# The first router pass of each expert stage moved into the stage before it; a re-cut front stage; no engine loops

### What does this kernel compute?

```python
x = x + 0.5 * _L0_ffn_ref(_layernorm(x), ...)
x = x + _L0_attn_ref(_layernorm(x), ...)
x = x + 0.5 * _L0_ffn_ref(_layernorm(x), ...)
x = x + 0.5 * _L1_ffn_ref(_layernorm(x), ...)
x = x + _L1_attn_ref(_layernorm(x), ...)
x = x + 0.5 * _L1_ffn_ref(_layernorm(x), ...)

def _L1_ffn_ref(x, ...):                      # E = 32 experts, K = 8
    logits = x @ Wr + br
    top_v, top_i = top_k(sigmoid(logits), K)
    top_w = top_v / (sum(top_v) + 1e-09)
    w_full = scatter(top_w at top_i)          # tokens x 32
    shared = (silu(x @ Wg_s + bg_s) * (x @ Wu_s + bu_s)) @ Wd_s + bd_s
    gate = silu(einsum('th,ehi->eti', x, Wg) + bg)
    up = einsum('th,ehi->eti', x, Wu) + bu
    down = einsum('eti,eih->eth', gate * up, Wd) + bd
    return shared + einsum('te,eth->th', w_full, down)
```

### Which lines change?

The router's pieces become functions of a global super number. For super 0 of each expert stage they run inside `ffn0` or `attention(1)`, along with the store and spread of its weights; the expert stage starts at its second step. The first rows' normalised tokens for it go to `z`, written by GpSimd. In the front, the statistics of incoming and outgoing rows are interleaved and written to `moments` directly, with semaphores in place of drains; the second normalisation moves from VectorE to ScalarE as scale and shift, the shift made by GpSimd; the router part lags one step more. All `Fori` loops are unrolled.

```diff
+        first_tiles = z[:].rearrange("p h (t c) -> p (h t) c", t=TPB)
...
+        def spread_weights(sp, g):
+            n, par = g % SUPERS, g % 2
+            sp.wait_ge(s_wT32, g + 1)
+            sp.dma_start(w_dram[n], wT[:, par, :]).then_inc(s_wst[par], 16)
+            sp.wait_ge(s_wst[par], (g // 2 + 1) * 16)
+            rows_of = w_dram[n].rearrange("(k e) t -> e k t", e=2)
+            for q in range(4):
+                wait(sp, s_gw, (g - 2) * PAIRS + 4 * q + 4)
+                for e in range(2):
+                    sp.dma_start(w_wide[64 * e:64 * e + 64, par, 4 * q:4 * q + 4, :],
+                                 rows_of[e, 4 * q:4 * q + 4, :].partition_broadcast(INTER))\
+                        .then_inc(s_wide[par][q], 16)
...
+            route = (wide_low, dve_logits, dve_best, dve_strike, dve_sums, dve_inverse, dve_weights)
             with nc.Block() as block:
                 @block.vector
                 def _(dve):
@@ ffn0 @@
                     for b in range(BATCH):
                         if b + 2 < BATCH:
                             apply_ln(dve, b + 2, b % 2, ln0 + b + 2)
-                        if b == BATCH - 1:
-                            first_wide(dve, 0, st0 + 2, ln0 + BATCH)
                         update_step(dve, b, b % 2)
-                    wide_low(dve, 0, 0, 0)
+                        if b >= 6 and b - 6 < len(route):
+                            route[b - 6](dve, 0)
...
+                    for b in range(2, BATCH):
                         product_step(pe, b, b % 2)
-                    wide_transposes(pe, 0, 0, 0)
+                        if b + 2 < BATCH:
+                            transpose_step(pe, b + 2, b % 2)
+                        if b == 5:
+                            wide_transposes(pe, 0, first_tiles)
+                        if b == 7:
+                            pe_logits(pe, 0)
+                        if b == 14:
+                            pe_weights(pe, 0)
...
+                    for b in range(2, BATCH):
+                        copy_step(act, b, b % 2)
+                        if b == 6:
+                            wide_high(act, 0)
+                        if b == 8:
+                            act_affinities(act, 0)
+                        if b == 15:
+                            act_weights(act, 0)
...
+                    for b in range(BATCH):
+                        rstds(pool, b * TPB, TPB, b + st0, b % 2)
+                        if b == 2:
+                            pool.wait_ge(s_rstd, st0 + 2)
+                            apply_wide(pool, nc.gpsimd, 0, first_tiles, 0)
+                        if b == 8:
+                            pool_affinities(pool, 0)
+                        if b == 10:
+                            pool_sums(pool, 0)
+                        if b == 12:
+                            pool_parts(pool, 0)
+                @block.sync
+                def _(sp):
+                    spread_weights(sp, 0)
@@ front @@
+                    for t in range(BATCH + 4):
+                        if t < BATCH:
+                            rstds(pool, t * TPB, TPB, t, t % 2, s_first)
+                        if t >= 4:
+                            b = t - 4
+                            two = slice(b * TPB, (b + 1) * TPB)
+                            rstds(pool, b * TPB, TPB, b, 2 + b % 2)
+                            pool.wait_ge(s_rstd, b + 1)
+                            nc.gpsimd.tensor_tensor(shift[:, two], moments[:, two, 0], rstd[:, two],
+                                                    ALU.mult).then_inc(s_product, 1)
+                            pool.wait_ge(s_product, b + 1)
+                            nc.gpsimd.tensor_scalar(shift[:, two], shift[:, two], -1.0, None, ALU.mult).then_inc(s_shift, 1)
...
                     def dve_step(t, par):
                         if t < BATCH:
-                            stats(dve, t * TPB, TPB, s_first[0])
+                            read_rows(0, t, s_read_in, s_first[0])
+                        if 4 <= t <= BATCH + 3:
+                            dve.wait_ge(s_xup, t - 3)
+                            dve.wait_ge(s_xn, t - 3)
+                            read_rows(TPB, t - 4, s_read_out, s_stat)
+                        if t < BATCH:
+                            moments_of(0, t, s_read_in, s_first[0])
                         if 1 <= t <= BATCH:
                             apply_step(t - 1, 1 - par, 0, s_first[2], s_xnT_ps, s_xn)
+                        if 4 <= t <= BATCH + 3:
+                            moments_of(TPB, t - 4, s_read_out, s_stat)
                         if 3 <= t <= BATCH + 2:
...
                                                            0.5, x2, ALU.mult, ALU.add).then_inc(s_xup, 1)
-                            stats(dve, b * TPB, TPB)
-                        if 5 <= t:
-                            apply_step(t - 5, 1 - par, TPB, s_rstd, s_rxnT_ps, s_rxn)
...
+                    def normalise(b):
+                        act.wait_ge(s_shift, b + 1)
+                        wait(act, s_rxnT_ps, b - 1)
+                        for i in range(TPB):
+                            T = b * TPB + i
+                            last = nc.scalar.activation(xn[:, b % 2, TPB + i, :], X[:, T, :], ACT.Identity,
+                                                        bias=shift[:, T:T + 1], scale=rstd[:, T:T + 1])
+                        last.then_inc(s_rxn, 1)
@@ attention(1): routes = not masked @@
+                if routes and c == BATCH:
+                    pe_weights(pe, SUPERS)
...
+                if routes and c == BATCH - 1:
+                    pe.wait_ge(s_max, (a0 + BATCH) * HEADS)
+                    wide_transposes(pe, SUPERS, first_tiles)
...
+                if routes and c == BATCH - 1:
+                    pe_logits(pe, SUPERS)
...
+                if routes and c == BATCH:
+                    act.wait_ge(s_s2, (a0 + BATCH) * HEADS)
+                    act_weights(act, SUPERS)
                 exps(1)
...
+                if routes and c == BATCH - 1:
+                    wide_high(act, SUPERS)
                 exps(4)
...
                 exps(7)
+                if routes and c == BATCH - 1:
+                    act_affinities(act, SUPERS)
...
                 reduces(7)
+                if routes and c == BATCH - 1:
+                    for step in (dve_logits, dve_best, dve_strike, dve_sums, dve_inverse, dve_weights):
+                        step(dve, SUPERS)
...
                     if masked:
                         first_rows(dve, ln0 + BATCH, st0 + 2)
-                    else:
-                        first_wide(dve, SUPERS, st0 + 2, ln0 + BATCH)
-                        wide_low(dve, 0, 0, SUPERS)
...
+                        if routes and b == BATCH // 2:
+                            pool.wait_ge(s_rstd, st0 + 2)
+                            apply_wide(pool, nc.gpsimd, 0, first_tiles, SUPERS)
+                        if routes and b == BATCH - 3:
+                            for step in (pool_affinities, pool_sums, pool_parts):
+                                step(pool, SUPERS)
...
+                    if routes:
+                        spread_weights(sp, SUPERS)
@@ experts @@
-            def run(step, engine):
-                step(0, -1, -2, 0, True, False, False)
+            def run(step):
                 step(1, 0, -1, 1, True, True, False)
-                with engine.Fori(1, SUPERS // 2 - 1) as two:
...
+                for n in range(2, SUPERS):
+                    step(n, n - 1, n - 2, n % 2, True, True, True)
...
                     dve.wait_ge(s_rstd, st0)
-                    run(lambda *a: dve_step(dve, *a), dve)
+                    apply_wide(dve, nc.vector, 1, xn[:, 1], m0)
+                    run(lambda *a: dve_step(dve, *a))
```

More of the change, by code:

```diff
@@ L65, in program @@
         rstd = sb("rstd", [P, TILES])
+        shift = sb("shift", [P, TILES])
         minus_half = sb("minus_half", [P, TPS])
@@ L172, in program @@
         s_rxn = sem("s_rxn")
+        s_read_in = sem("s_read_in")
+        s_read_out = sem("s_read_out")
+        s_product = sem("s_product")
+        s_shift = sem("s_shift")
         s_rxnT_ps = sem("s_rxnT_ps")
@@ L232, in program @@
         s_aff = sem("s_aff")
+        s_best = sem("s_best")
         s_rank = sem("s_rank")
@@ L299, in apply_ln, with apply_wide @@
             last.then_inc(s_xn, 1)
-        def apply_wide(engine, ops, n, par, before):
+        def apply_wide(engine, ops, n, rows, before):
             wait(engine, s_xps, before + n - 1)
@@ L305, in apply_wide, with wide_transposes @@
                 T = n * TPS + t
-                last = ops.tensor_scalar(xn[:, par, t, :], X[:, T, :], moments[:, bass.ds(T, 1), 0],
-                                               rstd[:, bass.ds(T, 1)], ALU.subtract, ALU.mult)
+                last = ops.tensor_scalar(rows[:, t, :], X[:, T, :], moments[:, bass.ds(T, 1), 0],
```

(192 more changed lines are left out.)

81 lines of the change are left out of this document (13 added, 68 removed).

### What did one profiled run look like?

The page is one execution under the profiler, slowest core; times in us unless marked ns, Lnnn a source line. Parts: engine busy times, 40 slices in busy tenths (PEclk is TensorE's granted clock), DMA queues, the critical chain, the costliest instruction groups (busy, mean ns, idle before and its releaser), DMA issues. The chain is left out here.

```text
span 1294.4 us, 25652 instructions
## 1 busy us (share of the span) xinstructions
PE 1090.0 (84%) x8748; PEld 539.5 (42%) x8748; DVE 984.9 (76%) x2245; ACT 818.0 (63%) x1297; POOL 523.8 (40%) x657
## 2 busy tenths in 40 slices
PE   6837888888765899999999588888885899999998
PEld 3413444444343344444444244444442344444443
DVE  7885888888755778777888488888883677777775
ACT  1354888888712566666665388888883466666664
POOL 4460021111123566666666101111102466666664
PEclk9866999999967899999999699999997899999999
DMA  6000000000001556666553000000001666666552
GB/s 215 1 6 2 2 2 3 2 3 2 2 1 38 120 110 131 132 132 122 107 103 67 0 2 2 2 2 2 2 2 28 122 118 139 141 140 138 122 123 55
DMA packets 46746, 78.92 MB, mean 61 GB/s; under 512 B 4550, under 2 KB 12172, under 8 KB 46252
## 3 DMA queue, kind: packets, MB, share of 16 engines
q1 hardware_dynamic: 46636, 77.49, 28.3%
HBM read 74.20 MB, written 3.28 MB: 60 GB/s over the span
## 5 line engine op out<-in xcount | busy, mean ns | idle before, releaser
L1015 DVE TENSOR_REDUCE mz<-PS 128x2 f16<-128x512 f32 x512 | 331.0, 691 | 85.7 <-PE PS L777 80.8
L1369 POOL TENSOR_TENSOR stacks<-hid,hid_hi 128x512 f16<-128x512 f32 x256 | 295.5, 1160 | 218.6 <-ACT hid_hi L1263 218.6
L953 ACT ACTIVATE probs<-PS 128x1024 f32<-128x1024 f32 x256 | 261.7, 1022 | 52.5 <-PE PS L769 51.7
L1273 ACT ACTIVATE PS<-PS,m_bg 128x512 f32<-128x512 f32 x256 | 169.1, 660 | 165.6 <-PE PS L1201 165.2
L1309 DVE TENSOR_TENSOR probs<-PS,w_wide 128x512 f32<-128x512 f32 x256 | 176.0, 687 | 106.7 <-ACT PS L1273 92.7
L1314 DVE SCALAR_TENSOR_TENSOR hid<-PS,m_bu,probs 128x512 f32<-128x512 f32 x256 | 192.3, 751 | 11.1
L274 POOL TENSOR_TENSOR var_eps<-moments,epsilon 128x2 f32<-128x2 f32 (+1 forms) x88 | 17.6, 200 | 444.9 <-DVE moments L1053 388.0
L1263 ACT CAST hid_hi<-hid 128x512 f16<-128x512 f32 (+1 forms) x272 | 166.0, 610 | 38.5 <-DVE hid L1314 37.5
L800 PE MATMUL PS<-probs,vp 128*32 128x256 f32 x2048 | 140.0, 392 | 1.9 <-ACT probs L953 1.9
L769 PE MATMUL PS<-stacks 32*128 32x256 f16 x1024 | 101.5, 275 | 27.4 <-ACT probs L953 16.9
L1199 PE MATMUL PS<-x_hi,wg_hi 128*128 128x512 f16 x272 | 105.1, 386 | 4.5 <-DVE probs L1309 4.5
(11 more groups left out here) (171 smaller groups left out, 1747.7 us busy)
## 6 DMA issues: line engine op xcount, KB each, us to landing
w_wide<-w_scratch SPq DMA_DIRECT2D x128, 512.0 KB, 11.4
out_dram<-X SPq DMA_DIRECT2D x8, 256.0 KB, 16.0
w_wide<-wg_dram SPq DMA_DIRECT2D x1, 1088.0 KB, 8.1
w_wide<-wu_dram SPq DMA_DIRECT2D x1, 1088.0 KB, 10.2
w_wide<-wd_dram SPq DMA_DIRECT2D x1, 1088.0 KB, 10.9
w_scratch<-wT SPq DMA_DIRECT2D x16, 64.0 KB, 1.6
X<-x_dram SPq DMA_DIRECT2D x1, 768.0 KB, 5.1
sel<-sel_dram SPq DMA_DIRECT2D x1, 512.0 KB, 4.0
```

What stands on the lines that cost most here:

```text
L953: nc.scalar.activation(probs[:, h % 8:h % 8 + 2, :, :], PS[:, 0:2, :].rearrange("p b (t q) -> p b t q", t=TPB), ACT.Exp, scale=SCORE_SCALE ...
L1015: nc.vector.tensor_reduce(mz[:, :, u // 2, lane + ROW_MAX], PS[:, s1_bank(row, u, i), :].rearrange("p (t k) -> p t k", t=TPB), AX.X, ALU.m ...
L1273: nc.scalar.activation(gate_shared if k == 0 else gate, gate, ACT.Silu, bias=m_bg[0:m, e:e + 1], scale=1.0 / WS).then_inc(s_silu, 1)
L1369: nc.gpsimd.tensor_tensor(hid_lo[:, r, :], hid[:, r, :], hid_hi[:, r, :], ALU.subtract).then_inc(s_hlo, 1)
```

### What were the times without the change?

| what | value |
|---|---|
| median of 3 runs | 1298.07 us (1296.7 to 1298.93) |
| profiled execution, its own time | 1296.22 us |
| profiled execution, span | 1294.4 us |
| busy share PE / DVE / ACT / POOL | 84% / 76% / 63% / 40% |
| granted TensorE clock, 0 to 32 us, 32 to 64 us (front) | 1.00, 0.89 |
| DVE busy in 32 to 64 us | 28.00 us |
| PE busy in 400 to 410, 410 to 420, 420 to 430, 430 to 440 us | 1.25, 7.28, 4.93, 10.00 us |
| PE busy in 980 to 990, 990 to 1000, 1000 to 1010 us | 4.21, 4.62, 3.25 us |
| ACT busy in 960 to 970, 970 to 980, 980 to 990 us | 7.53, 6.68, 1.25 us |
| POOL L274 (the add of epsilon), mean | 200 ns |

### What did the forecast say?

Nothing was taken to bound the whole kernel, only three stretches locally. Front 12, first expert stage 10 and second 12.5 us sum to about 35 us saved: 1263 us, from 1251 to 1276 us.

### Faster or slower?

The kernel now needs 2.8% less time.

The changed kernel takes 1261.86 us in the median of four runs (1261.09 to 1263.78), the kernel before 1298.5 us beside it: a ratio of 0.9716, with a 95% interval of 0.969 to 0.9741. The profiled execution took 1263.78 us, its span is 1262.0 us; against the span before of 1294.4 us that is 32.4 us, and the following account is of these two executions.

What follows compares the result with a forecast made beforehand.

Steps and rivals of the forecast that it cites:

- Second junction: Before the second expert stage: the chain from logits to first weight use starts behind ScalarE's exponentials, saving 12 to 13 us.
- First junction: Before the first expert stage: the weights' store follows the last transposed tokens' copy, gaining some 10 us.
- the store some 10 us earlier, and all behind it with it: Before the first expert stage: the weights' store, issued at 412.3 us, moves some 10 us earlier and everything after it follows.
- Front: Front stage: GpSimd becomes the limit at about 3.0 us; 12 to 16 steps save 0.7 us each, about 12 us altogether.
- Work added to busy stages: Stage before the first expert stage: VectorE pays about 2.4 us more for the work moved into it.
- Unrolled loops as nothing: All loops: unrolling counts as nothing, because the expert stage's steps repeat evenly, looped or not.
- The strongest way to the other side, 1304 us: Inserted steps delay busy engines, TensorE's lower clock binds the front, unrolled code needs fetching: 1304 us; chance of slower 0.03.

### Why was the prediction right?

The main cause is that the first 512 tokens' router pass, with the store and spread of its weights, left the two starts of the expert stages: with the old front kept, the kernel took 1272.89 us beside 1297.64, 24.8 us of the 36.6. Of these, unrolled loops by themselves are about 4 us (1294.22 beside 1298.82, with 1 to 7 us as the interval), so some 21 us are left to the router. The new front by itself is 12.4 us (1285.22 beside 1297.64). In the points below, a junction is the change from a stage into an expert stage, and the first use is the first product of an expert unit with the spread weights.

- *Second junction, 12 to 13 us expected: right in size, in part by luck.* The prediction let the chain from the router's scores to the first use begin right behind the attention's last exponentials. The first use moved from 1006.22 to 977.01 us, 10.3 us more than those exponentials had gained, and 3.2 us followed. About 2.4 us of these 3.2 came from TensorE, which in the kernel before restarted at 1.2 GHz (granted clock 0.50 in 990 to 1000 us) and ran eleven unit products behind the first use 0.43 us apart instead of 0.215, where the changed kernel is at the full rate from about 978 us, and 0.8 us from four unrolled steps. The prediction placed the whole gain in the chain, and the clock's part made up for what the chain fell short.
- *First junction, about 10 us expected: 8.3, of which 5.5 up to the first use and 2.8 behind it.* The step "the store some 10 us earlier, and all behind it with it" was right in its first half only. Counted from the dense layer's start, the store came 8.6 us earlier (35.35 against 43.90 us), but the first use only 5.5. The preceding stage doesn't end before SyncE has issued all eight transfers of the spread (6.29 us), so every compute engine sat idle from 395.35 to 401.0 us. With six of the eight issues put into the expert stage the kernel took 1258.81 us, 3 us less; from store to first use it then took 9.5 us instead of 12.9. The missing time was in the issuing, not in the router. The prediction kept the spread's DMA partly exposed; in the changed kernel the first use waits for ScalarE (1.36 us) and no longer for the transfers.
- *Front, about 12 us expected: 12.4 alone, by two errors that cancelled, so by luck.* The first error is the size of GpSimd's work: the prediction counted 3.0 us per step (one row of 256 tokens) and took this for the limit, which saves 0.7 of 3.69 us. GpSimd's sequence took 2.47 us, and the step became 2.38. In part this is the gap of 0.18 us between the add and the power of each root, which belonged to the engine loop and is 0.07 to 0.08 us unrolled. VectorE, counted at 2.6 us, was busy for about 1.9 (3.23 of 4.00 us in 32 to 36 us). Whether TensorE, busy in 16.00 of 16.00 us, or GpSimd, which never waits there, now sets the step is not shown: no run relieves one of them alone. So 1.3 us are saved per step. The second error is the tail, which the prediction did not count: VectorE, done with its rows at 49 us, waited 9.83 us for the router scores, a wait that the kernel before does not have. On ScalarE the normalisation of the next row stood between the rectification and the copy that the next hidden product needs, and TensorE went down to 1.2 GHz from about 53 us on. With the copy put first the kernel took 1256.48 us, 5.4 us less, and the wait was 5.42 us.
- *Work added to busy stages: small, as expected.* The dense layer grew by 2.0 us (36.2 to 38.2 us from its first transposes to its last root), against 2.4 forecast. The attention before the second junction grew by 2.6 us (259.83 to 262.45 us from its first product to its last exponentials). Most of that is not the routing: 2.3 us of it were lost before the first of the router's steps there (GpSimd's normalisation at 884.58 us), the rest before the router's transposes (952.97 us), and VectorE's routing steps run behind its last maxima. Where the 2.6 us go stays open.
- *Unrolled loops as nothing: wrong, by a small term.* The expert step went from 35.61 to 35.40 us. The prediction read from even steps that loops are free; but all looped steps carry the cost, so evenness doesn't show it. The steps outside the loop in the same trace (35.42 us) would have.
- *The strongest way to the other side, 1304 us, didn't occur.* The lower clock did bind the front's tail, but for 11 us and not for the whole stage; and unrolled code by itself made the kernel faster, not slower.

ScalarE's part follows a rule that the Trainium skill states in "TensorE: Matmul & The Clock Gate", under "Architectural detail: the array is 16× 32×32, not 1× 128×128": ScalarE works its queue strictly in order. The trace agrees: the copy began at 52.44 us, at the end of the normalisation, although the transposes that it copies had ended on TensorE at 51.63 us; once the two had changed places it began at 50.71 us, right behind the rectification.

### What carries over to other kernels?

Work at a stage's start that depends only on the stage's first rows can run inside the stage before, and it is worth most where engines there are running empty; look then at what the stage's end waits for, a DMA issuing program included. When a fast engine is relieved, follow the next chain through the engines that work in order: an operation for a later row, put in front of one that the current row needs, lengthens every row. To see what a loop costs, compare a looped step with an unrolled one of the same trace, not looped steps with one another.

### What did the runs show of the hardware that wasn't expected?

- SyncE takes about 0.64 us to issue each 512 KB transfer of the spread (median at the first junction, with one of 1.5 us; eight in 5.33 to 6.29 us), and the end of a stage waits for the last issue: 0.7 to 0.8 us behind it the next stage began, at both junctions.
- A pair of dependent GpSimd operations sat 0.18 us apart in an engine loop and 0.07 to 0.08 us unrolled.
- TensorE fell to the lower clock level (1.2 GHz) in the front's tail at about 53 us, after 16.00 busy us in 32 to 48 us and 1.49 busy of 2 us in 50 to 52 us, with gaps of 0.2 to 0.3 us between its groups. With the shorter rows of the exchanged order it was busy for 1.81 of every 2 us from 48 to 56 us and kept the full level there. Why it fell is not shown.
